# The divided dense MLP, with the transfers of one expert tile put behind the splits on GpSimd

## The chip, the cores and the metric

The kernel runs on one core of one Trainium2 chip. The metric is the device time of one execution in microseconds (us). The engines are TensorE (PE in the rows; PEld is its weight load), VectorE (DVE), ScalarE (ACT), GpSimd (POOL) and SyncE, which only issues transfers (SPq). The median of three runs of the kernel before is 266.68 us, from 265.09 to 266.83.

## The reference, cut to what matters

Four sequences of 512 tokens, 128 wide. The input is normalised; an attention layer with a gate, a state recurrence and a dense MLP works on it, and beside it a mixture of eight experts, of which each token takes two. Both are added to the input.

```python
xn = _layernorm(x)
# layer A, per sequence
a = layernorm(xn, ln1)
attn = windowed_attn(a)                       # 16 heads of 8, windows of 32
y = scan(s = A*s + (a @ B_w + a @ W_u)) @ C_w
x1 = xn + g * attn + (1 - g) * y
xa = x1 + gelu(layernorm(x1, ln2) @ mlp_W1 + mlp_b1) @ mlp_W2 + mlp_b2
# layer B, all 2048 tokens: top 2 of 8 experts
eo[e] = gelu((xhat * exp_ln_w[e] + exp_ln_b[e]) @ w1[e] + b1[e]) @ w2[e] + b2[e]
xb = ln_stats(sum_k weight_k * eo[selected_k]) * out_ln_w + out_ln_b
out = x + xa + xb
```

All matrix products are float32. The dense MLP widens 128 to 512 and back (four chunks of 128); an expert does the same.

## The kernel before, in words

Routing comes first: tokens are sorted into 39 expert tiles of 128 rows. Then the four sequences are worked through one after the other by `attend(b, beside)`, which exists once on each engine. A phase b has twelve numbered places, and `beside(n)` at place n does as many expert steps as `PLAN[b][n]` says. An expert step t is, on TensorE, the transpose of tile t+2, the first layer of tile t+1 (into bank S0 or S1) and the second layer of tile t (into bank EO); on ScalarE a scaled copy and four GELUs; on VectorE `finish(t)`, which adds the bias to EO and writes `eo`; on GpSimd one gather of the rows of tile t+8 (line 506) and one scatter of tile t's results to DRAM (line 513). SyncE loads the experts' weights, one packet of 579 KB a tile, into a ring of six.

In every phase places 0 to 3 lie ahead of the attention loop, 4 to 11 behind it. The loop runs over eight chunks c: TensorE makes the scores (line 828), VectorE shifts and subtracts the maximum (1144 to 1151), ScalarE takes the exponential, VectorE transposes (1157), GpSimd masks and divides the result over two windows in `split(b, c)` (470), TensorE multiplies with V into bank OV (788). TensorE's program puts the product of the split n = c-3 behind the scores of chunk c. After the loop VectorE takes the reciprocals of the denominators (1162) and scales (1165), TensorE projects (778 into GC), VectorE mixes gate and recurrence (1174 to 1179), forms the second layer norm (1182 to 1196), and TensorE transposes the normalised rows (875) to ScalarE, which writes `hT`.

The dense MLP of phase b-1 is done in phase b: `mlp1(b-1)` (line 895, four products into banks GA and GB, with four GELUs on ScalarE, line 665) behind place 5, and `mlp2(b-1)` (902, a bias row and 16 products into bank OV) behind place 7. VectorE's `sum_up` (1215) adds it behind place 7. The last phase has nothing left to follow it, so it does its own MLP also, at places 9 and 10.

The experts' results come back at the end. SyncE waits until every scatter has landed (401) and issues eight loads of 256 KB (404), two for each sequence, sequence 0 first. ScalarE scales the first half of them in `weigh(0)` when the loads of sequences 0 and 1 are in, and the second half in `weigh(1)` when all are in (658), both between its last copy of `yS` and its table load for GELU, so ahead of the last `hT` and the last four GELUs. VectorE's `combine(0)` (1235) stands in its program at place 6 of the last phase, ahead of the second layer norm's last step; `combine(1)` stands at place 8. GpSimd takes a power for each half (537, 539), ScalarE normalises the halves (700) behind the last GELUs, VectorE finishes and SyncE stores.

GpSimd's program of a phase before the change is: places 0 to 3, eight splits, `add_y` (481), places 4 and 5, `norm2` (461), places 6 to 11. In the last phase PLAN gives 1, 2, 2 and 1 steps at places 0 to 3, and none after. The step at place 3 of the last phase is that of tile 38, the last of all.

Of the kernel before, what the change touches and what calls it, by code (L numbers as in the profile page):

```python
# [16 lines left out]
P = 128  # L17
# [53 lines left out]
AHEAD = 2  # L71
PLAN = ((0, 0, 0, 0, 3, 2, 2, 1, 1, 1, 1, 1),
# [3 lines left out]
HALF = T * P  # L76
ROWS = K * HALF + 1
# [35 lines left out]
def program(nc, x_d, const_d, vec_d, row_d, wqkv_d, wo_d, wug_d, bw_d, cw_d, m1_d, m2_d,  # L113
# [5 lines left out]
    with ctx:  # L119
# [219 lines left out]
        def sequences(attend, step, start=lambda n: None, end=lambda n: None):  # L339
# [13 lines left out]
            for b in range(NB):  # L353
                attend(b, lambda n: beside(b, n))

        def he_before(b, n):


            return min(NT, sum(map(sum, PLAN[:b])) + sum(PLAN[b][:n]) - AHEAD + 1)
# [61 lines left out]
        def _(pool):  # L421
# [63 lines left out]
            def attend(b, beside):  # L485
                for n in range(4):
                    beside(n)
                for c in range(NCH):
                    split(b, c)
                if b:  # L490
                    add_y(b)
                else:
                    for t in range(2, RING):
                        gather(t)
                    pool.wait_ge(oid_ready, 1)
                for n in range(4, 6):
                    beside(n)
                norm2(b)
                for n in range(6, STEPS):
                    beside(n)  # L500
# [42 lines left out]
        def _(act):  # L543
# [51 lines left out]
            def attend(b, beside):  # L595
# [42 lines left out]
                for n in range(4, 6):  # L638
                    beside(n)
                if b:  # L640
                    mlp(b - 1, [GA, GB, GA, GB])
                for n in range(6, 9):
# [4 lines left out]
                beside(9)  # L647
                if b == NB - 1:
                    mlp(b, [GA, GB, GC, GA])
                for n in range(10, STEPS):  # L650
# [56 lines left out]
        def _(pe):  # L707
# [84 lines left out]
            def attend(b, beside):  # L792
                pe.wait_ge(xa_ready, b + 1)
                need(pe, act_gelu, FC * (b - 1))
                need(pe, act_hT, b)
                mm(GA[:, :], wqkv[:, 0:D], xa[:, :], start=True, stop=True).then_inc(pe_q, 1)
                mm(GB[:, :], wqkv[:, D:2 * D], xa[:, :], start=True, stop=True).then_inc(pe_k, 1)
                if b:
# [22 lines left out]
                for c in range(NCH + 3):  # L821
                    if c < NCH:

                        pe.wait_ge(dve_sub, NCH * b + c + 1)
                        for k in range(2):
                            j = 2 * c + k
                            for m in range(4):
                                last = mm(S[c % 2][m * W:(m + 1) * W, k * 256:(k + 1) * 256],  # L828
                                          qT[:, j * W:(j + 1) * W], kx[:, m, :, j * W:(j + 2) * W],
                                          start=True, stop=True)  # L830
                        last.then_inc(pe_scores, 1)
                    if c == 3:
                        pe.wait_ge(dve_scan, b + 2)
# [5 lines left out]
                        last.then_inc(pe_y, 1)  # L839
                        need(pe, dve_acc, b - 1)  # L840
                    if c >= 3:
# [13 lines left out]
                last.then_inc(pe_pv, 1)  # L855
                pe.wait_ge(dve_sub, NCH * b + NCH + 2)
                beside(4)
                pe.wait_ge(dve_rden, 2 * b + 1)
# [5 lines left out]
                beside(5)  # L864
                if b:
                    mlp1(b - 1, [GA, GB, GA, GB])
                for n in range(6, 8):
                    beside(n)
                if b:
                    pe.wait_ge(dve_oT, 2 * b + 2)  # L870
                    mlp2(b - 1)
                beside(8)
                pe.wait_ge(dve_h, b + 1)
# [3 lines left out]
                beside(9)  # L877
                if b == NB - 1:
                    mlp1(b, [GA, GB, GC, GA])
                beside(10)  # L880
                if b == NB - 1:
                    pe.wait_ge(dve_acc, b)
                    mlp2(b)
                beside(11)

            def mlp1(b, banks):
                pe.wait_ge(act_hT, b + 1)
                for c in range(FC):
                    if c == 0:
                        pe.wait_ge(act_y, min(b + 3, NB + 1))  # L890
                    if c == 1 and b + 1 < NB:
                        pe.wait_ge(dve_rden, 2 * b + 4)
                    if banks[c] in banks[:c]:
                        pe.wait_ge(act_gelu, FC * b + banks.index(banks[c]) + 1)
                    mm(banks[c][:, :], m1[:, c * P:(c + 1) * P], hT[:, :], start=True, stop=True).then_inc(pe_mlp1, 1)  # L895

            def mlp2(b):
                bias_row(OV[:, :], R_M2)
                for c in range(FC):
                    pe.wait_ge(act_gelu, FC * b + c + 1)  # L900
                    for t in range(TB):
                        last = mm(OV[:, t * P:(t + 1) * P], gT[:, c, t * P:(t + 1) * P], m2[:, c, :],  # L902
                                  start=False, stop=(c == FC - 1), skip_group_check=True)
                last.then_inc(pe_mlp2, 1)

# [40 lines left out]
        def _(v):  # L946
# [147 lines left out]
            def attend(b, beside):  # L1094
# [37 lines left out]
                for c in range(NCH + 1):  # L1132
# [21 lines left out]
                    if c >= 1:  # L1154
                        i = c - 1
                        v.wait_ge(act_exp, NCH * b + i + 1)
                        v.transpose(pS[:, 2 * i:2 * i + 2, :, :].rearrange("p a g q -> p (a g q)"),  # L1157
                                    pr[:, i % 2, :]).then_inc(dve_pT, 1)
                for h in range(2):
                    q = slice(h * SEQ // 2, (h + 1) * SEQ // 2)  # L1160
# [38 lines left out]
                beside(7)  # L1199
                if b:  # L1200
                    sum_up(b - 1)
                beside(8)
# [7 lines left out]
            def sum_up(b):  # L1210
                v.wait_ge(pe_mlp2, b + 1)
                v.wait_ge(xh_out[b], 16 * K)
                if b == 0:
                    v.wait_ge(xh_gap, 16)
                tt(acc[:, bass.ds(b * TB, TB), :], tok3(OV[:, :]), tok3(mix[:, 0, :]), ALU.add
                   ).then_inc(dve_acc, 1)
# [110 lines left out]
```

## Time and profile before

| | us |
|---|---|
| median of three runs | 266.68 |
| the profiled execution | 266.36 |
| its span (first to last instruction) | 264.5 |
| TensorE matmul busy | 199.6 (75%) |
| VectorE busy | 176.5 (67%) |
| ScalarE busy | 153.9 (58%) |
| GpSimd busy | 141.3 (53%) |
| mean granted TensorE clock | 0.923 |

Times in rows are us from the start of the span. In a row of the timeline stand its start, how long its instructions took, the engine, the line, what it writes and reads, and in square brackets how long the engine had been idle and what ended that.

### The profile page before, as it was taken

The page shows a single profiled execution, that of the slowest core. Times are in us where ns is not written, and L with a number is a line of the kernel's source. Part 1 is how long each engine was busy: PE and PEld are TensorE (multiplying, and loading weights), DVE is VectorE, ACT ScalarE, POOL GpSimd, SP SyncE. Part 2 cuts the span into 40 slices and gives each one's busy share as a digit, 9 for nine tenths or more (in the row PEclk, how much of TensorE's full clock was granted, in tenths as well). Part 3 has the DMA queues.
Part 4 walks back from the last instruction along what each step waited for, and adds up shares of the span by engine and source line. Part 5 has one row for each costly group of instructions (what it writes and reads, how often), then busy time and mean ns, then how long its engine had stood idle before and what let it go on. Part 6 is the DMA issues. An engine that isn't in the chain of part 4 may idle for free.

```text
span 264.5 us, 6027 instructions
## 1 busy us (share of the span) xinstructions
PE 199.6 (75%) x2151; PEld 150.5 (57%) x2151; DVE 176.5 (67%) x506; ACT 153.9 (58%) x378; POOL 141.3 (53%) x142
## 2 busy tenths in 40 slices
PE   0087117967999997769999988789999959689920
PEld 0054003537999694339798774376997935347610
DVE  3848999973562389787521589966234389969954
ACT  1077992266668794244737892346477843483761
POOL 1140004887787778894647776876543446821230
PEclk9999757975999999998999999979999999979995
DMA  6773003921489967002578875006576006500022
GB/s 201 205 211 107 0 0 109 374 84 50 140 251 377 323 203 245 14 2 64 169 219 225 254 229 165 2 12 203 135 211 203 20 22 188 143 2 0 1 79 79
DMA packets 23023, 36.55 MB, mean 138 GB/s; under 512 B 2833, under 2 KB 16498, under 8 KB 22994
## 3 DMA queue, kind: packets, MB, share of 16 engines
q1 hardware_dynamic: 20498, 31.06, 37.8%
q0 software_dynamic: 2496, 5.12, 6.7%
q8 instruction: 17, 0.28, 0.4%
q14 instruction: 12, 0.10, 0.1%
HBM read 30.46 MB, written 5.70 MB: 137 GB/s over the span
## 4 chain that ended last, share of the span: by engine, by line
PE 45%; DVE 37%; POOL 5%; issue 5%; ACT 3%; DMA 2%; POOLq 0%; SPq 0%; ACTq 0%; DVEq 0%
PE S L919 13%; PE EO L930 12%; DVE smax L1146 5%; DVE sc L1151 4%; DVE S L1144 3%; DVE pS L1157 3%; PE OV L902 3%; POOL pT L470 2%; PE XT L911 2%; DVE pT L1065 2%; DMA x<-in_x 2%; DVE comb L1235 2%; PE GA L895 1%; POOL expert_rows L513 1%; DVE states L1130 1%
## 5 line engine op out<-in xcount | busy, mean ns | idle before, releaser
L513 POOL DMA_INDIRECT expert_rows<-eo,oid x39 | 43.7, 1121 | 32.9 <-DVE eo L1222 26.8
L506 POOL DMA_INDIRECT xg<-token_rows,gid x39 | 39.3, 1009 | 37.4 <-DVE gid L1076 23.0
L675 ACT ACTIVATE heT<-S,pk 128x128 f32<-128x128 f32 x156 | 44.7, 376 | 11.3 <-PE S L919 10.8
L470 POOL TENSOR_TENSOR pT<-pS,const 128x512 f32<-128x512 f32 x32 | 40.5, 1274 | 11.1 <-DVE pS L1157 11.1
L1222 DVE TENSOR_TENSOR eo<-EO,pk 128x128 f32<-128x128 f32 x39 | 11.3, 291 | 50.5 <-PE EO L930 45.7
L919 PE MATMUL S<-xeT,pk 128*128 128x128 f32 x312 | 44.7, 290 | 0.0
L930 PE MATMUL EO<-pk,heT 128*128 128x128 f32 x312 | 42.8, 282 | 0.7 <-DVE eo L1222 0.7
L919 PEld LDWEIGHTS S<-xeT,pk 128*128 128x128 f32 x312 | 41.1, 205 | 1.7 <-issue 1.4
L930 PEld LDWEIGHTS EO<-pk,heT 128*128 128x128 f32 x312 | 39.5, 198 | 1.1 <-ACT heT L675 0.6
L828 PE MATMUL S<-kx,qT 128*32 128x256 f32 x512 | 34.0, 390 | 7.5 <-DVE sc L1151 5.8
L631 ACT ACTIVATE pr<-sc 128x256 f32<-128x256 f32 x32 | 13.4, 418 | 43.8 <-DVE sc L1151 43.8
L685 ACT ACTIVATE xeT<-XT,pk 128x128 f32<-128x128 f32 x39 | 18.2, 467 | 17.3 <-PE XT L911 15.8
L828 PEld LDWEIGHTS S<-kx,qT 128*32 128x32 f32 x512 | 14.9, 112 | 18.4 <-DVE sc L1151 9.6
L788 PE MATMUL OV<-pT,vx 128*32 128x64 f32 (+1 forms) x512 | 15.1, 243 | 12.8 <-POOL pT L470 12.7
L788 PEld LDWEIGHTS OV<-pT,vx 128*32 128x32 f32 x512 | 10.0, 122 | 25.9 <-POOL pT L470 25.5
L610 ACT ACTIVATE kx<-kT,const 128x512 f32<-128x512 f32 x31 | 19.9, 715 | 0.0
L902 PEld LDWEIGHTS OV<-m,gT 128*128 128x128 f32 x128 | 14.9, 192 | 0.8 <-issue 0.7
L902 PE MATMUL OV<-m,gT 128*128 128x128 f32 x128 | 14.9, 275 | 0.0
L1146 DVE TENSOR_REDUCE smax<-S 128x8 f32<-128x256 f32 x32 | 13.6, 424 | 1.1
L1151 DVE TENSOR_TENSOR sc<-S,smax 128x256 f32<-128x256 f32 x32 | 13.6, 424 | 1.1
L1157 DVE STREAM_TRANSPOSE pS<-pr 128x256 f32<-128x256 f32 x32 | 13.9, 435 | 0.5
L1111 DVE TENSOR_SCALAR kx<-kT,const 128x512 f32<-128x512 f32 x33 | 13.8, 487 | 0.0
(194 smaller groups left out, 326.8 us busy)
## 6 DMA issues: line engine op xcount, KB each, us to landing
pk<-in_pk SPq DMA_DIRECT2D x39, 579.0 KB, 5.4
token_rows<-xhat SPq DMA_DIRECT2D x8, 256.0 KB, 3.6
pk<-expert_rows SPq DMA_DIRECT2D x8, 256.0 KB, 5.2
x<-in_x SPq DMA_DIRECT2D x4, 256.0 KB, 3.9
xg<-token_rows,gid POOLq DMA_INDIRECT x39, 3.8
expert_rows<-eo,oid POOLq DMA_INDIRECT x39, 4.6
m<-in_m SPq DMA_DIRECT2D x2, 256.0 KB, 3.7
out<-comb SPq DMA_DIRECT2D x1, 512.0 KB, 3.0
```

The source lines that it names most:

```text
L470: pool.tensor_tensor(pT[:, k, :, :, :].rearrange("p a g s q -> p (a g) s q"), pS[:, k, :, :].rearrange("p a g q -> p (a g) q").unsqueeze(2 ...
L506: pool.indirect_dma_start(xg[:, u, :], None, xh_d, bass.IndirectOffsetOnAxis(ap=gid[:, t:t + 1], axis=0)).then_inc(row_in[u], 16)
L513: pool.indirect_dma_start(es_d, bass.IndirectOffsetOnAxis(ap=oid[:, t:t + 1], axis=0), eo[:, u, :], None).then_inc(row_out[u], 16)
L675: ins = act.activation(heT[:, u, c * P:(c + 1) * P], S[u][:, c * P:(c + 1) * P], ACT.Gelu, bias=pk[:, b1 + c:b1 + c + 1])
L788: last = mm(OV[g * W:(g + 1) * W, kb * W:(kb + n) * W], vx[:, kb, g * W:(g + 1) * W], rhs, start=first, stop=(kb == NBLK - 1), skip_group_ ...
L828: last = mm(S[c % 2][m * W:(m + 1) * W, k * 256:(k + 1) * 256], qT[:, j * W:(j + 1) * W], kx[:, m, :, j * W:(j + 2) * W], start=True, stop ...
L902: last = mm(OV[:, t * P:(t + 1) * P], gT[:, c, t * P:(t + 1) * P], m2[:, c, :], start=False, stop=(c == FC - 1), skip_group_check=True)
L919: last = mm(S[u][:, c * P:(c + 1) * P], pk[:, w + c * P:w + (c + 1) * P], xeT[:, u, :], start=True, stop=True)
L930: last = mm(EO[:, 0:P], heT[:, u, c * P:(c + 1) * P], pk[:, w + c * P:w + (c + 1) * P], start=(c == 0), stop=(c == FC - 1))
L1146: v.tensor_reduce(smax[:, c % 2, :], own, AX_X, ALU.max).then_inc(dve_max, 1)
L1151: tt(sc[:, c % 2, :].rearrange("p (u k) -> p u k", u=8), own, smax[:, c % 2, :].unsqueeze(2).to_broadcast([P, 8, W]), ALU.subtract).then_i ...
L1157: v.transpose(pS[:, 2 * i:2 * i + 2, :, :].rearrange("p a g q -> p (a g q)"), pr[:, i % 2, :]).then_inc(dve_pT, 1)
```

## The change

`mlp1(b)` moves into phase b itself, behind place 9 in every phase (banks GA, GB, GC, GB), with its GELUs. `mlp2` is cut into its four chunks. In phases 1 to 3 the chunks of phase b-1 stand in TensorE's attention loop, behind the scores of c = 1 and 2 and in the rounds c = 8 and 9, and write bank EO; the last phase's own go to OV at the end as before. `sum_up(b-1)` moves on VectorE to the place between the loop's last transpose and the reciprocals. TensorE waits for it ahead of place 4. PLAN gives one step from place 11 to place 7 in phases 0, 1 and 2. On GpSimd the step of place 3 is issued behind the eight splits, in every phase; in phase 0 that place has none.

```diff
-PLAN = ((0, 0, 0, 0, 3, 2, 2, 1, 1, 1, 1, 1),
-        (1, 1, 1, 1, 1, 1, 1, 1, 1, 1, 1, 1),
-        (1, 1, 1, 1, 1, 1, 1, 1, 1, 1, 0, 1),
+PLAN = ((0, 0, 0, 0, 3, 2, 2, 2, 1, 1, 1, 0),
+        (1, 1, 1, 1, 1, 1, 1, 2, 1, 1, 1, 0),
+        (1, 1, 1, 1, 1, 1, 1, 2, 1, 1, 0, 0),
         (1, 2, 2, 1, 0, 0, 0, 0, 0, 0, 0, 0))
+MLP2_AT = (1, 2, 8, 9)
# GpSimd
             def attend(b, beside):
-                for n in range(4):
+                for n in range(3):
                     beside(n)
                 for c in range(NCH):
                     split(b, c)
+                beside(3)
# ScalarE
-                if b:
-                    mlp(b - 1, [GA, GB, GA, GB])
...
                 beside(9)
-                if b == NB - 1:
-                    mlp(b, [GA, GB, GC, GA])
+                mlp(b, [GA, GB, GC, GB])
# TensorE, start of a phase
-                need(pe, act_gelu, FC * (b - 1))
+                need(pe, act_gelu, FC * (b - 1) + 1)
                 need(pe, act_hT, b)
                 mm(GA[:, :], wqkv[:, 0:D], ...)
+                need(pe, act_gelu, FC * b)
                 mm(GB[:, :], wqkv[:, D:2 * D], ...)
# TensorE, loop over c, behind the scores
+                    if b and c in MLP2_AT:
+                        if c == MLP2_AT[0]:
+                            need(pe, dve_eo, eo_before(b, 4))
+                        mlp2(b - 1, MLP2_AT.index(c), EO)
...
-                        need(pe, dve_acc, b - 1)
# TensorE, behind the loop
+                need(pe, dve_acc, b)
                 beside(4)
...
-                if b:
-                    mlp1(b - 1, [GA, GB, GA, GB])
...
-                if b:
-                    pe.wait_ge(dve_oT, 2 * b + 2)
-                    mlp2(b - 1)
...
                 beside(9)
-                if b == NB - 1:
-                    mlp1(b, [GA, GB, GC, GA])
+                mlp1(b, [GA, GB, GC, GB])
                 beside(10)
                 if b == NB - 1:
-                    pe.wait_ge(dve_acc, b)
-                    mlp2(b)
+                    for c in range(FC):
+                        mlp2(b, c, OV)
# VectorE
+                if b:
+                    sum_up(b - 1)
                 for h in range(2):
                     ... (reciprocals)
...
                 beside(7)
-                if b:
-                    sum_up(b - 1)
```

## Rows read from the trace of the kernel before

**Rows 1.** The page, part 4: shares of the chain that ended last

```profile
PE 45%; DVE 37%; POOL 5%; issue 5%; ACT 3%; DMA 2%; POOLq 0%; SPq 0%; ACTq 0%; DVEq 0%
```

**Rows 2.** Timeline of TensorE between the loops of phases 1 and 2

```profile
124.82 1.02 PE L895 MATMUL GA<-hT,m 128*128 128x512 f32 x2
...
128.45 0.27 PE L911 MATMUL XT<-const,xg 128*128 128x128 f32 x1
...
132.24 0.38 PE L765 MATMUL OV<-rowp,sel 96*128 96x512 bf16 x1
...
136.03 0.27 PE L911 MATMUL XT<-const,xg 128*128 128x128 f32 x1
```

**Rows 3.** Timeline of GpSimd ahead of the loop of phase 1

```profile
103.90 0.98 POOL L506 DMA_INDIRECT xg<-token_rows,gid  x1 [0.30 <-issue]
...
106.19 3.74 POOL L470 TENSOR_TENSOR pT<-pS,const 128x512 f32<-128x512 f32 x3
```

**Rows 4.** Timeline of VectorE in the same loop, its one idle stretch

```profile
108.77 0.43 DVE L1144 COPY_PREDICATED S<-const,S 128x256 f32<-128x256 int32 x1 [1.17 <-PE S L828]
```

**Rows 5.** Timeline of TensorE in the loop of phase 2

```profile
160.42 1.07 PE L828 MATMUL S<-kx,qT 128*32 128x256 f32 x16 [0.93 <-DVE sc L1151]
161.68 1.07 PE L828 MATMUL S<-kx,qT 128*32 128x256 f32 x16 [0.18 <-DVE sc L1151]
...
163.90 1.05 PE L828 MATMUL S<-kx,qT 128*32 128x256 f32 x16
...
172.93 0.66 PE L788 MATMUL OV<-pT,vx 128*32 128x64 f32 x16 [1.15 <-POOL pT L470]
```

**Rows 6.** Timeline of VectorE in the loop of phase 2: chunk 4 begins

```profile
165.08 0.40 DVE L1144 COPY_PREDICATED S<-const,S 128x256 f32<-128x256 int32 x1
```

**Rows 7.** Timeline of TensorE in phase 0, behind the loop

```profile
75.19 1.13 PE L930 MATMUL EO<-pk,heT 128*128 128x128 f32 x8 [0.23 <-DVE eo L1222]
```

**Rows 8.** Busy time by stretch: PE, PEld, DVE, ACT, POOL; then granted clock, DMA, GB/s

```profile
30.00:34.00 4.00, 0.00 (x0) 0.00 (x0) 3.73 (x12) 4.00 (x8) 0.00 (x0) 0.50 0.00 0
...
118.40:122.00 3.60, 3.60 (x20) 3.59 (x19) 2.51 (x3) 1.60 (x5) 1.65 (x2) 0.56 0.07 18
```

**Rows 9.** Timeline of GpSimd, then of SyncE's queue: last scatter, the loads behind it

```profile
216.08 1.63 POOL L513 DMA_INDIRECT expert_rows<-eo,oid  x1 [2.18 <-DVE eo L1222]
...
219.13 6.15 SPq L404 DMA_DIRECT2D pk<-expert_rows  x8
```

**Rows 10.** Line 404: the fourth and the eighth of the loads, with landing

```profile
L404 SPq DMA_DIRECT2D pk<-expert_rows x1: 507/507/507, 220.7 to 220.7; - x1
...
DMA to landing us min/median/max: 5.5/5.5/5.5
...
L404 SPq DMA_DIRECT2D pk<-expert_rows x1: 696/696/696, 224.6 to 224.6; - x1
...
DMA to landing us min/median/max: 6.1/6.1/6.1
```

**Rows 11.** Timeline of GpSimd: the last two splits of the last phase

```profile
229.48 2.50 POOL L470 TENSOR_TENSOR pT<-pS,const 128x512 f32<-128x512 f32 x2 [0.32 <-DVE pS L1157]
```

**Rows 12.** Timeline of ScalarE at the end

```profile
229.88 4.77 ACT L658 ACTIVATE pk<-pk,gw 128x128 f32<-128x128 f32 x16
234.67 1.28 ACT L590 ACT_TABLE_LOAD   x1
...
244.47 0.78 ACT L645 ACTIVATE hT<-GC,vec 128x512 f32<-128x512 f32 x1 [3.77 <-PE GC L875]
...
249.63 3.17 ACT L700 ACTIVATE comb<-comb,nmr,rstd 128x128 f32<-128x128 f32 x8
255.41 3.19 ACT L700 ACTIVATE comb<-comb,nmr,rstd 128x128 f32<-128x128 f32 x8 [2.62 <-POOL nmr L539]
```

**Rows 13.** Timeline of VectorE at the end

```profile
240.51 2.18 DVE L1235 SCALAR_TENSOR_TENSOR comb<-pk,gw 128x128 f32<-128x128 f32 x8
...
246.37 0.69 DVE L1215 TENSOR_TENSOR xhat<-OV,mix 128x512 f32<-128x512 f32 x1
```

More of the change, by code:

```diff
@@ L354, in sequences, with eo_before @@
                 attend(b, lambda n: beside(b, n))
+        def eo_before(b, n):
+            return min(NT, sum(map(sum, PLAN[:b])) + sum(PLAN[b][:n]) - AHEAD)
         def he_before(b, n):
@@ L864, in attend @@
                 beside(5)
-                if b:
-                    mlp1(b - 1, [GA, GB, GA, GB])
-                for n in range(6, 8):
+                for n in range(6, 9):
                     beside(n)
-                if b:
-                    pe.wait_ge(dve_oT, 2 * b + 2)
-                    mlp2(b - 1)
-                beside(8)
                 pe.wait_ge(dve_h, b + 1)
@@ L887, in mlp1 @@
                 pe.wait_ge(act_hT, b + 1)
+                pe.wait_ge(act_y, b + 2)
+                pe.wait_ge(dve_rden, 2 * b + 2)
                 for c in range(FC):
[L889 to L892, printed above, removed]
                     if banks[c] in banks[:c]:
@@ L895, in mlp1, with mlp2 @@
                     mm(banks[c][:, :], m1[:, c * P:(c + 1) * P], hT[:, :], start=True, stop=True).then_inc(pe_mlp1, 1)
[L897 to L904, printed above, removed]
+            def mlp2(b, c, out):
+                if c == 0:
+                    bias_row(out[:, :], R_M2)
+                pe.wait_ge(act_gelu, FC * b + c + 1)
+                for t in range(TB):
+                    last = mm(out[:, t * P:(t + 1) * P], gT[:, c, t * P:(t + 1) * P], m2[:, c, :],
+                              start=False, stop=(c == FC - 1), skip_group_check=True)
+                if c == FC - 1:
+                    last.then_inc(pe_mlp2, 1)
             def rows_T(t):
@@ L1214, in sum_up @@
                     v.wait_ge(xh_gap, 16)
-                tt(acc[:, bass.ds(b * TB, TB), :], tok3(OV[:, :]), tok3(mix[:, 0, :]), ALU.add
+                tt(acc[:, bass.ds(b * TB, TB), :], tok3((EO if b < NB - 1 else OV)[:, :]), tok3(mix[:, 0, :]), ALU.add
                    ).then_inc(dve_acc, 1)
```

## The prediction

> **What bounds the kernel now.** I read the page's chain first, then the chain in order of time, then the timeline of each engine through one phase and through the end. The chain is TensorE for 45% and VectorE for 37% of the span [rows 1], and the two alternate. Between two attention loops TensorE runs its expert steps and dense products with hardly a gap, so whatever is added there or taken away counts fully. Inside the loops VectorE sets the pace, and TensorE has gaps. At the end VectorE, GpSimd and ScalarE hand over to each other, and TensorE is hardly on the path. One more hold: ahead of the loop of phase 1 GpSimd is behind, its first split starts only at 106.19, straight behind a gather and a scatter [rows 3], and VectorE stands idle for 1.17 us [rows 4]. In phases 2 and 3 its splits are on time.
>
> **Part 1, TensorE between the loops.** mlp1 takes 128.45 - 124.82 = 3.63 us, mlp2 136.03 - 132.24 = 3.79 [rows 2]. There are three stretches: 0 to 1, 1 to 2, 2 to 3. mlp1(0) is new in the first (+3.6); in the other two mlp1(b) takes the place of mlp1(b-1), which changes nothing; mlp1(2) leaves the end, where it was hidden. mlp2(0) and mlp2(1) leave the second and third: -7.6. mlp2(2) leaves the end, hidden too. The second use of GB behind its GELU costs what the second use of GA costs now. The query and key products wait for the GELUs of the same phase only a tenth; the last GELU ends as the query product does.
>
> **Part 2, the hold of phase 1.** A gather and a scatter together take 106.19 - 103.90 + 0.30 = 2.6 us of GpSimd [rows 3]. The pair moved behind the splits, and the 3.6 us later loop, bring the first split in time: -1.2 [rows 4]. In phases 2 and 3 the same move gains nothing, since nothing waited. What was queued behind the splits is late by 2.6: `add_y`, the gather of a tile six steps ahead of its use, and `norm2`, which had waited longer than that. From the loop of phase 1 to that of phase 2 GpSimd has twelve pairs of 2.6 and two small operations of some 1.2, about 34 us. The loop of phase 1 ends at about 118 and chunk 4 of phase 2 starts at 165 [rows 6]; less mlp2 that still leaves some 40. It stays ahead, and I take nothing.
>
> **Part 3, mlp2 in the loops.** A bias row and eight products are 3.79 - 3 x 0.89 = 1.1 us, the next eight 0.89 (3.57 over four chunks). In phase 2 the gaps ahead of the scores of c = 2 and 3 are 0.93 and 0.18 [rows 5]. So 2.0 of work against 1.1 of gaps: the scores of chunk 4 start at 163.90 now, end some 0.1 before VectorE takes them at 165.08 [rows 5, 6], and will end about 0.7 late. From there TensorE has room again in every chunk, so the loop is 0.7 longer, once per phase; in phase 3, where VectorE enters the loop later against TensorE and the first chunk of mlp2 is wholly hidden, 0.6. Together +2.0. The chunks at c = 8 and 9 fall into TensorE's waits for the splits, 0.7 and 1.15 [rows 5]: nothing. Bounds: 0 if the scores are never late; 3 x 3.8 = 11.4 if no chunk is hidden. The row of the gap is the nearest, so 2.0. `sum_up` (0.7 [rows 13]) goes ahead of the reciprocals, where VectorE afterwards waits for the last product anyway: hidden, and -0.7 at the end.
>
> **Part 4, the clock behind the loops.** Between 118.4 and 122.0 the granted clock is 0.56, so mostly the lower level of 1.2 GHz [rows 8]; before it fell TensorE was in the gappy end of the loop. The two late chunks fill that end. It costs (1 - 0.56) x 3.6 = 1.6 us. If the clock stays at 2.4 GHz, 1.2 of that come back in phase 1 and 0.5 in phase 2, where the fall lies earlier and `oT` comes to be last: -1.7. Bounds: -1.7, and +0.5 if the chunks themselves run at 1.2 GHz. I take -1.7.
>
> **Part 5, a short wait behind the loop.** mlp1(b-1) stood between places 5 and 6. Without it the step of place 7 wants EO while VectorE is in the second norm. Phase 0 has this order now and waits 0.23 [rows 7]. There two steps stood between the projection and that wait, in phases 1 and 2 it is one less, so I take 0.4 each: +0.8 (0 to 1.8).
>
> **Part 6, the last scatter.** This is where the move on GpSimd costs. In the last phase the step behind the splits is that of tile 38, and SyncE loads nothing back before its scatter has landed. Now it is issued at 216.08, and the first of eight loads at 219.13 [rows 9], of which 0.65 is that scatter's longer duration. The fourth load lands at 220.7 + 5.5 = 226.2, the eighth at 224.6 + 6.1 = 230.7 [rows 10], and ScalarE takes them at 229.88 without waiting [rows 12]. Behind the splits, which end at 231.95 [rows 11], the scatter starts at 232.1, the loads at 234.5, all 15.4 later. The fourth lands at 241.6, the eighth at 246.1. The slack was 12: `combine(0)` starts at 240.5 [rows 13] and needs eight scalings, 2.4 us, first. So:
> - VectorE: `weigh(0)` 241.6 to 244.0, combine 3.5 late, `sum_up` gone: the second half's power comes 2.8 late.
> - ScalarE: `weigh(1)` 246.1 to 248.5, table load and first GELU 1.5 [rows 12], so 250.0; then `hT`, mlp1(3) and four GELUs, from 244.5 to 249.7 now [rows 12], 5.25: 255.3. Then the sixteen normalisations, 6.36 [rows 12]: 261.6, against 258.6 now: 3.0 late.
> - TensorE will have stood idle from 236 to 247 but for the transposes. After such a wait its clock is low: 0.50 between 30 and 34, where it did nothing [rows 8]. At 1.2 GHz for as long as behind the loop of phase 1, about 3.2 us of (1 - 0.56) x 3.6 / 0.5, mlp1(3) takes 1.6 more, with a start that is not sharp 1.7; bounds 0 and 3.4 (all of mlp1 at half the clock). ScalarE waits for each product.
>
> The end is 3.0 + 1.7 = 4.7 late, between 2.8 and 6.4. The lower bound is VectorE's chain alone: the last four issues took 224.6 - 220.7 = 3.9 where the three before took 1.6 [rows 9, 10], and were they as quick and the clock high, ScalarE's chain would be 1.2 late.
>
> The Trainium skill ("TensorE: Matmul & The Clock Gate", "What's actually happening") calls the lower clock the state after an idle stretch and puts the ramp at under 1% of a typical span; as an estimate from it, at most 2.6 us here where rows 8 allow 3.4. By that the end would be at most 5.6 late. The stretch without work in rows 8 agrees on the low clock.
>
> The last scatter itself took 1.63 against 0.98 of others [rows 3, 9], in a stretch in which VectorE ran its scan; behind the splits I take 0.98. The Trainium skill ("SBUF — State Buffer", "Who interferes with whom") says VectorE in a two-port mode locks GpSimd out until it is done; by that the scatter could again be 1.6 long behind the splits, beside reciprocals, and the end 0.7 later still. No run here shows which of the two it is.
>
> **Sum.** 3.6 - 7.6 - 1.2 + 2.0 - 1.7 + 0.8 + 4.7 = +0.6. The span goes from 264.5 to 265.1; the profiled execution took 266.36, 1.9 more than its span, so 267.0. The median of the runs shown, 266.68, is 0.3 above that execution. What the loops give and what the end takes nearly cancel.
>
> **Rivals.**
> 1. Faster: the end costs only VectorE's 2.8, because the last four loads are issued quickly and the clock is up for mlp1(3). Then +0.6 - 1.9 = -1.3, 265.1; where the loops take the chunks for nothing besides, -3.3, 263.1. For it: the loop of phase 3 has more room [rows 5], and the slow issues are only four [rows 10]. Against it: 15.4 of delay meets 12 of slack, whatever the clock does. Chance 0.25, half of it below 264.0.
> 2. Slower, by one mechanism: the clock falls while the late chunks run. At 1.2 GHz the two take 3.6 instead of 1.8, VectorE waits in `sum_up` for them, and everything behind comes 2.0 later in each of three phases; and the -1.7 is gone: +0.6 + 6.0 + 1.7 = +8.3, 274.7. Two phases make 271.8, one 269.2; from two phases on it decides. For it: the clock had fallen when the product of 172.93 ran, 0.66 for 16 narrow products [rows 5], more than in the rounds before it. Against it: the extra work comes before that point. Chance 0.15.
> 3. Slower at the end alone: all of mlp1(3) at 1.2 GHz, and the scatter slow: +0.6 + 1.7 + 0.7 = +3.0, 269.4; with early chunks that cost 1.0 a phase instead of 0.7, 270.3. Chance 0.15.
> 4. The move on GpSimd does not do what it says: in phase 1 something else holds the first products, and the 1.2 stays: 268.2. Chance 0.05, inside the band of no change.
>
> **Numbers.** A measurement of this kernel can tell about 1% from no change, so 264.0 and 269.35 are the bounds. Forecast 0.4, rivals 0.25, 0.15, 0.15, 0.05. Faster: half of rival 1 and an edge of 0.04 of the forecast, 0.17. Slower: rival 2, 0.12 of rival 3 and an edge of 0.05, 0.32. Within 1%: the rest, 0.51. The range that keeps 8 in 10 leaves out rival 2's upper cases and the foot of rival 1: 263.6 to 270.8. The likeliest alone: 265 to 269.3.
>
> **What would show it.** Between the loops of phases 1 and 2 the distance from the first scores to the first scores is some 5 shorter, between phases 0 and 1 3.6 longer. In phase 1 the first split starts some tenths after the first transpose. VectorE waits for scores about 0.7 at chunk 4, in phases 1 to 3. The clock behind the loops of phases 1 to 3 reads 1.0. The first load starts 2.5 behind the last scatter, which stands behind the last split. `weigh(0)` waits for a load, `weigh(1)` too, and `hT` of phase 3 starts at `weigh(1)` plus 1.5. Between the last split and the end lie 37 us instead of 32.5. Wrong would be: waits for scores over 1.5 a phase, a low clock inside the loop, or an end that doesn't move.

## The result, and the profile after

| | before | changed |
|---|---|---|
| median on the same chip, us | 266.22 (265.09 to 266.83) | 269.37 (268.37 to 269.85) |
| the profiled execution | 266.36 | 268.37 |
| its span | 264.5 | 266.6 |
| TensorE matmul busy | 199.6 | 200.1 (75%) |
| mean granted TensorE clock | 0.923 | 0.922 |

The ratio on record is 1.0154, 95% interval 1.011 to 1.0199: slower by 1.5%. The medians of the table stand 3.15 apart, which is 1.2%. The forecast was 267.0, +0.6 on the profiled execution; the spans of the two profiled executions stand 2.1 apart. The profiled execution is the fastest of the four of the changed kernel; the others have spans of 267.3 to 268.1 at a clock of 0.905 to 0.911. So the traces show 2.1 of some 3 to 4, and the readings below explain that 2.1. The others ran at a clock that is lower on the mean; in which stretches, no trace here shows.

The page's chain of the changed kernel, against [rows 1]:

```profile
PE 45%; DVE 30%; ACT 10%; issue 5%; DMA 4%; SPq 2%; POOL 2%; ACTq 0%; DVEq 0%
```

VectorE's share fell from 37% to 30%. ScalarE's rose from 3% to 10%, and DMA with SyncE's queue from 2% to 6%: the end has changed hands.

To see where, I cut both traces at the first scores of each loop. TensorE's timeline of the changed kernel:

```profile
102.49 1.93 PE L831 MATMUL S<-kx,qT 128*32 128x256 f32 x32 [0.87 <-ACT heT L677]
...
156.35 1.93 PE L831 MATMUL S<-kx,qT 128*32 128x256 f32 x32 [0.87 <-ACT heT L677]
...
158.44 1.05 PE L900 MATMUL EO<-m,gT 128*128 128x128 f32 x8
...
171.80 1.16 PE L900 MATMUL EO<-m,gT 128*128 128x128 f32 x8
...
177.99 0.71 PE L780 MATMUL GC<-wo,oT 128*128 128x128 f32 x4 [0.81 <-DVE oT L1166]
...
183.92 1.13 PE L929 MATMUL EO<-pk,heT 128*128 128x128 f32 x8 [0.37 <-DVE eo L1221]
...
211.00 1.93 PE L831 MATMUL S<-kx,qT 128*32 128x256 f32 x32
```

Those scores start at 40.98, 100.01, 157.56 and 213.86 before, at 41.37, 102.49, 156.35 and 211.00 after. The differences:

| stretch | before | after | measured | forecast |
|---|---|---|---|---|
| start to phase 0 | 41.0 | 41.4 | +0.4 | 0 |
| phase 0 to 1 | 59.0 | 61.1 | +2.1 | +3.6 |
| phase 1 to 2 | 57.55 | 53.86 | -3.7 | -5.1 |
| phase 2 to 3 | 56.30 | 54.65 | -1.65 | -3.2 |
| phase 3 to the end | 50.64 | 55.6 | +5.0 | +5.3 |

The forecast column is the sum of the prediction's parts by stretch (-3.8 -1.2 +0.7 -1.2 +0.4 is the -5.1). The two middle stretches gave 2.9 less than forecast; the first took 1.5 less than forecast.

**The middle stretches, cut once more** at the end of the loop's second `oT`. VectorE's timeline of the changed kernel in the loop of phase 2 and behind it:

```profile
162.66 0.43 DVE L1143 COPY_PREDICATED S<-const,S 128x256 f32<-128x256 int32 x1 [0.32 <-PE S L831]
...
164.86 0.43 DVE L1143 COPY_PREDICATED S<-const,S 128x256 f32<-128x256 int32 x1 [0.50 <-PE S L831]
...
172.99 0.69 DVE L1214 TENSOR_TENSOR xhat<-EO,mix 128x512 f32<-128x512 f32 x1 [1.09 <-PE EO L900]
173.60 1.75 DVE L1163 RECIPROCAL rden<-GC 128x256 f32<-128x256 f32 x1
...
177.50 0.42 DVE L1166 TENSOR_TENSOR oT<-OV,rden 128x256 f32<-128x256 f32 x1
```

In phase 2 that `oT` starts 177.50 - 156.35 = 21.15 behind the first scores. Before, it started at 177.23, 19.67 behind them. That is 1.5 later, where 0.7 was forecast. In phase 1 it is 21.16 against 20.66, 0.5 later where -1.2 + 0.7 = -0.5 was forecast. The early chunks cost 0.32 + 0.50 in waits, about as forecast. The third row is what was not: VectorE, in `sum_up`, waits 1.09 for the chunk of c = 9, and only then takes its first reciprocal, 173.60 to 175.35. TensorE's last product with V, for which VectorE waited 1.35 before, ends here at 173.97 + 0.49 = 174.46. So `oT` is 0.9 later than that product would allow. So much for the loops, 1.0 and 0.8 worse than forecast; the other 0.4 and 0.8 were lost behind them.

The end of the changed kernel. SyncE's queue and ScalarE:

```profile
232.50 6.16 SPq L408 DMA_DIRECT2D pk<-expert_rows  x8
```

```profile
239.76 2.44 ACT L660 ACTIVATE pk<-pk,gw 128x128 f32<-128x128 f32 x8 [11.84 <-DMA pk<-expert_rows]
242.96 2.45 ACT L660 ACTIVATE pk<-pk,gw 128x128 f32<-128x128 f32 x8 [0.75 <-DMA pk<-expert_rows]
245.42 1.28 ACT L595 ACT_TABLE_LOAD   x1
...
246.82 0.76 ACT L648 ACTIVATE hT<-GC,vec 128x512 f32<-128x512 f32 x1
```

Against [rows 12]: there the sixteen scalings are one row without a wait, and end at 234.65. Here ScalarE waits 11.84 and 0.75, and they end at 245.41. TensorE behind them:

```profile
245.51 1.11 PE L876 MATMUL GC<-const,oT 128*128 128x128 f32 x4 [10.80 <-DVE oT L1197]
247.64 2.08 PE L893 MATMUL GA<-hT,m 128*128 128x512 f32 x2 [1.02 <-ACT hT L648]
...
251.21 1.70 PE L893 MATMUL GC<-hT,m 128*128 128x512 f32 x2
```

The product that takes 1.02 in [rows 2] takes 2.08 and 1.70: TensorE had been idle for 10.80. Windows (columns as in rows 8):

```profile
118.40:122.00 3.60, 3.38 (x68) 2.73 (x67) 2.83 (x4) 1.83 (x4) 3.15 (x4) 1.00 0.05 11
236.00:246.00 10.00, 0.49 (x3) 0.49 (x4) 6.54 (x29) 5.47 (x17) 1.04 (x1) 0.50 0.53 146
246.00:253.00 7.00, 5.98 (x10) 2.55 (x10) 6.73 (x34) 3.00 (x6) 2.60 (x2) 0.53 0.00 0
```

The granted clock behind the loop of phase 1 is 1.00 where [rows 8] has 0.56, and at the end it is 0.50 and 0.53, the lower level.

### The profile page after: what moved, and what is told of

Read it like the earlier page. It is cut to its first block, busy times and chain, and to the rows that moved or that the text cites. A ratio compares the mean times of both kernels' runs of the same rounds, so it can differ in the third digit from the quotient of the medians.

```text
span 266.6 us, 6027 instructions
## 1 busy us (share of the span) xinstructions
PE 200.1 (75%) x2151; PEld 148.6 (56%) x2151; DVE 176.7 (66%) x506; ACT 154.4 (58%) x378; POOL 141.7 (53%) x142
## 4 chain that ended last, share of the span: by engine, by line
PE 45%; DVE 30%; ACT 10%; issue 5%; DMA 4%; SPq 2%; POOL 2%; ACTq 0%; DVEq 0%
PE S L918 9%; PE EO L929 9%; PE S L831 5%; PE EO L900 4%; PE GB L893 3%; DVE smax L1145 3%; DVE sc L1150 3%; DVE rden L1163 3%; ACT heT L677 2%; ACT comb L702 2%; DVE S L1143 2%; SPq L408 2%; DVE pS L1156 2%; DMA pk<-expert_rows 2%; PE GA L893 2%
## 5 line engine op out<-in xcount | busy, mean ns | idle before, releaser
L511 POOL DMA_INDIRECT xg<-token_rows,gid x39 | 40.1, 1029 | 34.2 <-DVE gid L1075 23.0
L518 POOL DMA_INDIRECT expert_rows<-eo,oid x39 | 43.1, 1106 | 22.4 <-DVE eo L1221 14.3
L929 PE MATMUL EO<-pk,heT 128*128 128x128 f32 x312 | 41.9, 277 | 1.4 <-DVE eo L1221 1.4
L918 PE MATMUL S<-xeT,pk 128*128 128x128 f32 x312 | 42.8, 282 | 0.0
L918 PEld LDWEIGHTS S<-xeT,pk 128*128 128x128 f32 x312 | 39.4, 198 | 1.7 <-issue 1.4
L929 PEld LDWEIGHTS EO<-pk,heT 128*128 128x128 f32 x312 | 37.9, 192 | 2.3 <-issue 1.4
L790 PEld LDWEIGHTS OV<-pT,vx 128*32 128x32 f32 x512 | 9.2, 111 | 16.8 <-POOL pT L474 15.1
L790 PE MATMUL OV<-pT,vx 128*32 128x64 f32 (+1 forms) x512 | 13.8, 227 | 6.3 <-POOL pT L474 6.2
L900 PE MATMUL EO<-m,gT 128*128 128x128 f32 x96 | 13.6, 284 | 0.0
L900 PEld LDWEIGHTS EO<-m,gT 128*128 128x128 f32 x96 | 11.9, 191 | 2.8 <-issue 2.5
```

The source lines that it names most:

```text
L511: pool.indirect_dma_start(xg[:, u, :], None, xh_d, bass.IndirectOffsetOnAxis(ap=gid[:, t:t + 1], axis=0)).then_inc(row_in[u], 16)
L518: pool.indirect_dma_start(es_d, bass.IndirectOffsetOnAxis(ap=oid[:, t:t + 1], axis=0), eo[:, u, :], None).then_inc(row_out[u], 16)
L790: last = mm(OV[g * W:(g + 1) * W, kb * W:(kb + n) * W], vx[:, kb, g * W:(g + 1) * W], rhs, start=first, stop=(kb == NBLK - 1), skip_group_ ...
L900: last = mm(out[:, t * P:(t + 1) * P], gT[:, c, t * P:(t + 1) * P], m2[:, c, :], start=False, stop=(c == FC - 1), skip_group_check=True)
L918: last = mm(S[u][:, c * P:(c + 1) * P], pk[:, w + c * P:w + (c + 1) * P], xeT[:, u, :], start=True, stop=True)
L929: last = mm(EO[:, 0:P], heT[:, u, c * P:(c + 1) * P], pk[:, w + c * P:w + (c + 1) * P], start=(c == 0), stop=(c == FC - 1))
```

## The experiments

In all that follow, stretches are named by their two ends (first scores to first scores, as in the table above); ratios are to the kernel before on the same chip. The runs lie on different chips, so what one kernel gains on another is read from the ratios and from the stretches, not from the medians. A stretch is that of one profiled execution.

### The last scatter alone

The theory: the 5.0 at the end are the scatter of tile 38 behind the splits, and its loads. The last phase gets its old order back, the other phases keep the new one.

```diff
-                for n in range(3):
+                for n in range(4 if b == NB - 1 else 3):
                     beside(n)
                 for c in range(NCH):
                     split(b, c)
-                beside(3)
+                if b < NB - 1:
+                    beside(3)
```

> The changed kernel, but in the last phase the step of place 3 is issued ahead of the splits again (phases 1 and 2 keep the move). Theory A, the end is late because SyncE's eight loads wait for the last scatter: the loads start about 3 us behind the last scatter, under the loop; ScalarE's scalings wait for nothing; from the last loop's first scores to the end it takes 50.6 + 1.5 (longer loop) - 0.7 (sum_up gone) = 51.4 us instead of 55.6, so the time falls by 4.2, from 269.4 to about 265.2. Theory B, the loops with their chunks of mlp2 and a later start make the loss: the time stays within 1 us of 269.

And the other side: only the move on GpSimd, made to the kernel before.

```diff
-                for n in range(4):
+                for n in range(3):
                     beside(n)
                 for c in range(NCH):
                     split(b, c)
+                beside(3)
```

> The kernel before, with only the move on GpSimd (the step of place 3 behind the eight splits, in every phase). Here ScalarE's four GELUs of mlp(2) also stand behind the two scalings, and TensorE's mlp2(2) and the transposes of the last norm behind those GELUs. Theory A: the table load ends at about 250, the four GELUs take till about 253.5, mlp2(2) till 254.5, so hT starts about 11 later than the 244.5 of before; less 1.2 for the hold of phase 1: 272 to 275. Theory B, the loads need no more than their 12 us of slack: 265 to 267, faster by the hold of phase 1.

And the changed kernel without the move, in any phase (`range(4)`, and no `beside(3)` behind the splits).

> The changed kernel with no move on GpSimd: the step of place 3 ahead of the splits in all phases. Theory A: in phases 1 and 2 of the changed kernel GpSimd stands idle 3.5 us before the first split, more than the 2.6 of a gather and a scatter, so the move gains nothing there once the loop is 3.6 later: the same time as with only the last scatter put back, about 265.2, within 0.5. Theory B, the hold of phase 1 comes back: 1.2 more, 266.4.

| | median, us | ratio | 1 to 2 | 2 to 3 | 3 to the end |
|---|---|---|---|---|---|
| last_scatter_back | 265.63 | 1.0041 (1.0011 to 1.0071) | 53.87 | 54.66 | 52.4 |
| move_alone | 275.78 | 1.0428 (1.0381 to 1.0475) | 55.20 | 55.87 | 63.8 |
| no_move | 265.60 | 1.0045 (1.0011 to 1.008) | 53.82 | 54.64 | 52.2 |

One scatter put back takes the ratio from 1.0154 to 1.0041, which is some 3.0 us, and in the traces the last stretch is 3.2 shorter (55.6 to 52.4). The theory of the end stands. The last stretch had been expected at 51.4; the 1.0 that is missing is the low clock at the end (below). GpSimd and SyncE of last_scatter_back:

```profile
212.74 1.63 POOL L519 DMA_INDIRECT expert_rows<-eo,oid  x1 [2.18 <-DVE eo L1222]
...
215.78 5.72 SPq L408 DMA_DIRECT2D pk<-expert_rows  x8
```

no_move and last_scatter_back agree in the three stretches of the table to 0.2. So in this kernel the move on GpSimd gains nothing in phases 1 and 2: GpSimd of the changed kernel is idle ahead of its first split of phase 1, and 3.47 is more than the 2.6 of the pair that was moved away:

```profile
106.97 1.27 POOL L474 TENSOR_TENSOR pT<-pS,const 128x512 f32<-128x512 f32 x1 [3.47 <-DVE pS L1156]
```

In move_alone the loop of phase 1 is not later, and there the move is worth something: 57.55 to 55.20, with the hold of 1.17 gone and the clock up behind the loop (1.00 in 118 to 122). It loses all at the end. Its ScalarE, and TensorE:

```profile
240.23 2.44 ACT L659 ACTIVATE pk<-pk,gw 128x128 f32<-128x128 f32 x8 [11.66 <-DMA pk<-expert_rows]
...
247.39 0.67 ACT L666 ACTIVATE gT<-GA,vec 128x512 f32<-128x512 f32 x1
...
257.37 0.78 ACT L646 ACTIVATE hT<-GC,vec 128x512 f32<-128x512 f32 x1 [4.74 <-PE GC L876]
```

```profile
248.12 2.08 PE L896 MATMUL GA<-hT,m 128*128 128x512 f32 x2 [10.06 <-ACT gT L666]
```

Here ScalarE's GELUs of mlp1(2) are queued behind `weigh`, and mlp1(2), mlp2(2) and `sum_up` behind them, all still in front of the last `hT`: the last stretch is 13.2 longer, where the same move costs the changed kernel 3.2 to 3.4 (55.6 against 52.4 and 52.2). So it costs about four times as much where the last phase still has the work of the phase before to do. 272 to 275 had been expected, with `hT` 11 later; it is 12.9 later, since the second half of mlp1(2), and the first of mlp2(2) behind it, run at the lower clock as well (2.08 and 1.92 for a product).

### The clock at the end

Of the 5.0 the theory puts 1.7 down to the low clock. This kernel gives TensorE useless products of the identity with a constant into bank OV (which mlp2(3) overwrites) while it waits for the last `hT`. Nothing of the result changes.

```diff
+                if b == NB - 1:
+                    for _ in range(10):
+                        mm(OV[:, :], ident, const[:, 0:512], start=True, stop=True)
                 (the transposes of the normalised rows)
                 beside(9)
+                if b == NB - 1:
+                    mm(OV[:, :], ident, const[:, 0:512], start=True, stop=True)
                 mlp1(b, [GA, GB, GC, GB])
```

> The changed kernel with 11 products of no use (identity by a constant, 128x512, into the free bank OV) on TensorE in the last phase, ten between the projection and the transposes of the norm, one behind them; the result is not touched. Theory A, mlp1(3) took 6.2 us instead of 3.6 because the clock was at its lower level after 10.8 us without work: the granted clock reads 1.0 there, mlp1 takes about 3.6, ScalarE's first normalisations start about 2.5 earlier and the end, then bound by GpSimd's second power, comes 1.8 earlier: 267.6. Theory B, ScalarE's GELUs or the loads set that pace: no change, 269.4.

267.43, ratio 1.0128 (1.0082 to 1.0175), and the last stretch is 54.4 instead of 55.6. Its TensorE:

```profile
234.18 8.75 PE L876 MATMUL OV<-const 128*128 128x512 f32 x20
...
246.81 1.12 PE L898 MATMUL GA<-hT,m 128*128 128x512 f32 x2 [0.77 <-ACT hT L648]
```

The product is back at 1.12, and mlp1(3) takes 3.7 (246.81 to 250.53) instead of 6.0 (247.64 to 253.60). The last stretch is only 1.2 shorter, for one reason on VectorE and GpSimd: ScalarE's last eight normalisations wait 1.36 for the power of the second half. Nor is all of the 1.2 the clock's: ScalarE's second scaling starts 31.50 behind the first scores here and 31.96 in the changed kernel, so its loads landed 0.5 sooner. In the time the gain is not shown: the ratios differ by 0.7 us and their intervals overlap. The prediction had taken 1.7.

```profile
255.85 3.18 ACT L702 ACTIVATE comb<-comb,nmr,rstd 128x128 f32<-128x128 f32 x8 [1.36 <-POOL nmr L544]
```

### The late chunks and `sum_up`

The theory of the missing 1.4 and 1.6 in the middle: `sum_up` stands ahead of the reciprocals and waits for the last chunk. From last_scatter_back, `sum_up` is put behind the first reciprocal:

```diff
-                if b:
-                    sum_up(b - 1)
                 for h in range(2):
                     v.reciprocal(...)
+                    if b and h == 0:
+                        sum_up(b - 1)
```

> The changed kernel with the last scatter ahead of the last phase's splits, and sum_up on VectorE one instruction later, behind the first reciprocal. Theory A: in the changed kernel VectorE waits 1.1 us in sum_up for the last chunk of mlp2 and then runs it (0.6), while the first reciprocal (1.7) could run; behind it both are hidden, so oT comes about 0.85 earlier in each of phases 1 to 3: 265.6 - 2.5 = 263.1. Theory B, the products with V set oT and the step of place 4 now waits for sum_up instead: 265.6, no change.

263.49, ratio 0.9957 (0.9919 to 0.9995): the stretches are 53.64, 54.45 and 50.5, so 0.2, 0.2 and 1.9 shorter. I had expected 0.85 in each. Its VectorE in phase 2, and TensorE behind it:

```profile
171.00 1.72 DVE L1162 RECIPROCAL rden<-GC 128x256 f32<-128x256 f32 x1
172.64 0.63 DVE L1215 TENSOR_TENSOR xhat<-EO,mix 128x512 f32<-128x512 f32 x1
...
173.96 0.42 DVE L1167 TENSOR_TENSOR oT<-OV,rden 128x256 f32<-128x256 f32 x1 [0.70 <-PE OV L791]
...
176.08 0.42 DVE L1167 TENSOR_TENSOR oT<-OV,rden 128x256 f32<-128x256 f32 x1
```

```profile
182.52 1.13 PE L930 MATMUL EO<-pk,heT 128*128 128x128 f32 x8 [0.39 <-DVE eo L1222]
184.93 1.13 PE L930 MATMUL EO<-pk,heT 128*128 128x128 f32 x8 [0.27 <-DVE eo L1222]
```

The wait in `sum_up` is gone, and the second `oT` starts 176.08 - 155.51 = 20.57 behind the first scores instead of 21.15. That is 0.6 and not 0.85, since VectorE now waits 0.70 for the last product with V, which itself follows GpSimd's last split. And 0.4 of the 0.6 is given back behind the loop, 0.27 of it in a second wait for EO, which the changed kernel hasn't: in sum_up_later VectorE has that `eo` queued behind a wait of 1.03 for GpSimd's `norm2`. In the last phase 1.9 came back; 1.1 of them are mlp1(3) with a shorter stretch at the lower clock (5.1 long, 6.2 in last_scatter_back), and 0.8 is what was expected. So `sum_up` was the loss inside the loops, but in the middle phases its removal is mostly taken by what is late next; in the last phase, where VectorE's chain is the path, it counts in full.

From there the chunk of c = 2 goes to c = 7, so that one early chunk stays:

```diff
-MLP2_AT = (1, 2, 8, 9)
+MLP2_AT = (1, 7, 8, 9)
```

> As sum_up_later, and the second chunk of mlp2 in round c = 7 instead of c = 2. Theory A: the two early chunks make the scores of chunk 4 late (VectorE idle 0.1 and 0.5 in phase 3, more in 1 and 2); with only one early chunk VectorE waits for no scores, 0.6 less in each of three phases: 261.3. Theory B, three late chunks (3 x 0.98 us against gaps of 0.3, 0.7, 1.2 and 0.4) push the products with V and the row sums, and give it back: 263 or more.

262.59, ratio 0.9874 (0.9795 to 0.9953); the stretches 52.71 and 53.47, 0.93 and 0.98 shorter. The interval overlaps that of sum_up_later, so the gain is read from the traces. VectorE's waits for scores are gone, and in `sum_up` it waits 0.17 for EO. So the second early chunk had cost 0.9 to 1.0 a phase, where Part 3 had 0.7. The last stretch is 51.4 against 50.5, although mlp1(3) starts 0.5 sooner behind the first scores (31.88 against 32.41): in this execution mlp1(3) takes 6.55 (241.46 to 248.01), in that of sum_up_later 5.14, because the clock came back later.

### The clock, and everything together

last_scatter_back with seven useless products ahead of the last transposes and one behind them (again into OV, and nothing of the result changes):

> The changed kernel with the last scatter ahead of the last phase's splits, and eight products of no use on TensorE in the last phase (seven ahead of the norm's transposes, one behind). Theory A: mlp1(2) and mlp2(2) were not free to take out of the end, they had kept the clock up; with the loads hidden mlp1(3) still takes 6.2 us at the lower clock; kept up, it takes 3.6 and the end, then bound by GpSimd's second power, comes 1.8 earlier: 265.6 - 1.8 = 263.8. Theory B, the low clock cost the end only while the loads were late: 265.6.

264.64, ratio 0.9995 (0.9956 to 1.0033). The last stretch is 50.9 against 52.4. So the low clock cost 1.5 also with the loads hidden; in the time it is 1.2 by the ratios, with intervals that overlap. In last_scatter_back TensorE waits 7.48 and then runs mlp1(3) at the lower level:

```profile
241.70 1.12 PE L877 MATMUL GC<-const,oT 128*128 128x128 f32 x4 [7.48 <-DVE oT L1198]
243.69 2.07 PE L894 MATMUL GA<-hT,m 128*128 128x512 f32 x2 [0.87 <-ACT hT L649]
```

It is the absence of mlp1(2) and mlp2(2) from the last phase that lets it fall: they were hidden in time, yet kept the clock up. In the kernel before they fill that place, and the granted clock reads 1.00 from 236 to 254.

The last kernel is chunk_at_7 with those eight products.

> As chunk_at_7, with the eight products of no use of clock_up_hidden_loads. If the three gains are of different places and add up: 261.3 - 1.8 = 259.5, 2% under the kernel before (265.2 on the chip of the first experiments). If they hide each other, 261 or more.

261.39 (260.35 to 262.12), ratio 0.9859 (0.9805 to 0.9913): 1.4% faster than the kernel before, with stretches of 52.72, 53.54 and 49.6. It beats both kernels. If the three gains added up, 259.5 had been expected, and 261 or more if they hide each other: they do so in part. One part is in the rows: 1.1 of what sum_up_later gained at the end was a shorter mlp1(3), and useless products give the same thing. Against chunk_at_7 its last stretch is 1.8 shorter, but the two intervals overlap widely, and the times don't show that it is the faster of the two.

### The chunks' price, in the kernel before

To see what chunks cost without the rest of the change, useless products are put in the loops of the kernel before, into EO, in phases 1 to 3. Nothing of the result changes.

```diff
+                    if b and c in (8, 9):          # or (1, 2)
+                        need(pe, dve_eo, ...)
+                        for _ in range(8):
+                            mm(EO[:, 0:P], ident, const[:, 0:P], start=True, stop=True)
```

> The kernel before with 16 products of no use (identity by a constant, 128x128, into bank EO) on TensorE in the rounds c = 8 and 9 of the loops of phases 1 to 3, eight in each. Part 4 of the prediction alone. Theory A: the clock stays at 2.4 GHz behind the loops; from first scores to first scores phase 1 to 2 falls from 57.55 by 1.2 to 56.3, phase 2 to 3 from 56.3 by 0.5 to 55.8; the time falls by 1.5 to 2. Theory B, the clock falls all the same, or the products with V come later by what the filler takes: no gain or a loss of up to 1.

> The same filler in the rounds c = 1 and 2, behind the scores. Part 3 alone: 16 products take 1.78 us, the gaps are 1.11 and chunk 4 has 0.1 to spare. Theory A: about 0.5 longer in phase 2 (first scores to first scores of the next 56.3 to 56.8) and 0.3 at most in phase 3, nothing in phase 1, where VectorE waits 1.17 for GpSimd's first split at just that chunk: the time rises by about 0.8. Theory B, the products go into the gaps for nothing: no change. Theory C, they delay each chunk: 1.8 a phase.

268.83, ratio 1.0179 (1.0095 to 1.0264), and 270.62, ratio 1.0246 (1.0166 to 1.0326). Both were twice the real dose, by my mistake: a real chunk has four products, each of which shows as two records. The rows of late_filler_alone, beside the x8 of 171.80 above, show it:

```profile
168.31 2.05 PE L835 MATMUL EO<-const 128*128 128x128 f32 x16
```

Read as a double dose they still tell one thing: late chunks stop being free. Stretch 1 to 2 is 57.65 (before 57.55) though the clock behind the loop is 1.00. The same two with `range(4)`:

> As late_filler_alone with four products a round, 8 in all: the size of the real chunks, 0.98 us a round (the eight of before were 1.98). Theory A: the clock stays up behind the loops and nothing is pushed: first scores to first scores 57.55 to 56.5 and 56.3 to 55.8, the time 1 to 1.5 below the kernel before. Theory B: the last products with V still come later than VectorE's reciprocal, so what the clock gives is taken back: within 0.5 of before.

> As early_filler_alone with four products a round, 1.98 us together for the loop against gaps of 1.11 in phase 2. Theory A: chunk 4 of phase 2 is 0.7 late, that of phase 3 0.5, that of phase 1 none or 0.5, since VectorE waits 1.17 for GpSimd's split at that chunk: 0.7 on 56.3 and 0.5 at the end, 1.2 in all or up to 1.7. Theory C: more than 1 a phase.

| | median, us | ratio | 1 to 2 | 2 to 3 | 3 to the end |
|---|---|---|---|---|---|
| late_filler_half | 265.10 | 0.9987 (0.995 to 1.0025) | 56.28 | 55.71 | 51.4 |
| early_filler_half | 266.91 | 1.0053 (1.0029 to 1.0078) | 57.14 | 56.60 | 51.8 |

The windows behind the loop of phase 1, late_filler_half and then early_filler_half:

```profile
118.00:122.00 4.00, 3.96 (x34) 3.73 (x33) 3.22 (x6) 2.29 (x8) 2.38 (x3) 1.00 0.29 40
```

```profile
118.00:122.00 4.00, 4.00 (x43) 3.89 (x36) 2.64 (x4) 1.60 (x5) 1.96 (x2) 0.61 0.09 20
```

Late chunks of the right size shorten the two middle stretches by 1.3 and 0.6, as Part 4 had it (1.2 and 0.5), and hold the clock at 1.00; early chunks leave it low in phase 1 (0.61). The comparison rests on the one trace of the kernel before, and there is a rival to it: the clock does not always fall. In all ten traces with late products it stays at 1.00 behind the loops of phases 1 and 2. In the four without them it falls behind that of phase 1 in three, behind that of phase 2 in two; in move_alone it stays up behind both. So late chunks cost nothing as long as nothing on VectorE waits for them ahead of the reciprocals. In the changed kernel `sum_up` does. Over the whole kernel the gain of the late ones is not seen in the time (the interval holds 1); 1 to 1.5 had been expected. In the trace the last stretch is 0.7 longer. The early ones cost 1.4, the 0.5% of the ratio, but not as 0.7 a phase: -0.4 in phase 1, where the hold of [rows 4] covers them, +0.3 in phase 2, where the clock stays up in this trace (Part 4 gave 0.5 for that), +1.1 in the last stretch. Both last stretches grew where the clock was low. In late_filler_half it reads 0.51 from 214.4 to 216.4, inside the last loop, and the scores of two chunks take 3.40 from 214.87 on, where the kernel before needs 1.07 for each; its next splits wait 0.88 and 0.79 instead of 0.3. In early_filler_half it reads 0.50 from 234.0 to 240.0, over mlp1(2), which takes 5.3 (237.24 to 242.55) instead of 3.7. In the kernel before it is low from 231 to 234, ahead of mlp1(2). Nothing here shows that the filler causes either.

## Where the prediction was right, and where it was wrong

267.0 was forecast and the median is 269.37, inside the range that was given, but the likeliest class was no change, and the kernel is slower by more than 1%. Rival 3 has 269.4, nearly the median, but not by its mechanism: the scatter was not slow, and the end came later by 4.2 behind the last split, less than the 4.7 forecast. Part by part:

- **Part 1, right in its products, wrong in "where it was hidden".** mlp1(0) takes 3.6, mlp2 gone from between the loops is 3.8. But "mlp1(2) leaves the end, where it was hidden" and the same of mlp2(2) priced them at nothing. They held TensorE's clock up: without them it falls even with the loads hidden (52.4 against 50.9 with filler). The first stretch gave +2.1 instead of +3.6. From the projection of phase 0 to the first scores of phase 1 it is 100.01 - 67.21 = 32.8 before and 102.49 - 66.36 = 36.1 after, +3.3; the other -1.2 lies ahead of that, in code that the change doesn't touch, where the low clock ended sooner in this execution (0.94 in 64.5 to 67.0, and 0.51 in 64.0 to 67.0 before). It isn't the change's, and other executions need not have it: one reason why the medians differ by more than the traces. chunk_at_7, whose clock falls and comes back behind this loop as in the kernel before, has 62.7 for the whole stretch, 3.7 more than the 59.0. So the +3.6 was right, and the +2.1 was luck for the forecast.
- **Part 2, right on the hold, wrong on who lifts it.** The first split of phase 1 is in time, and no_move shows that the 3.6 later loop does it alone; move_alone shows that without the later loop the move does it too. Rival 4 (the 1.2 stays) is out as to its price, but the move on GpSimd does indeed nothing for the changed kernel.
- **Part 3, right on the early chunks** (0.32 + 0.50 of waits against 0.7; chunk_at_7 gives 0.93 and 0.98 back, though only one of the two was moved). **Wrong on the late ones with `sum_up`: "hidden".** This is the step that failed inside the loops. I had taken it that VectorE waits for the last product anyway, and had not asked whether what was put in that wait fits: from the end of the chunk at 172.96 to the end of the product at 174.46 there is 1.5, and `sum_up` and a reciprocal are 0.6 and 1.75. It costs 0.9, and sum_up_later gives 0.6 of it back inside the loop. Rival 2 named this same wait in `sum_up`, but with a low clock as its reason and 2.0 a phase as its price; the clock is 1.00 and the wait is there.
- **Part 4, right in the size.** The clock is 1.00 behind the loops of phases 1 and 2, and late_filler_half measures the gain at 1.3 and 0.6, against one trace of the kernel before.
- **Part 5, too small.** The waits for EO are 0.37, as taken; behind the loop 0.4 and 0.8 more than forecast were lost. In phase 2 TensorE's rows show part of it: the product that waits for EO and the one of the next step start 0.53 and 0.1 late, and the query and key products together take 1.91 (194.78 to 196.69) instead of 1.72, now that they stand straight behind the GELUs' products. The 0.5 that Part 4 gives phase 2 is counted in this part of the stretch, but in the kernel before the low clock ended at about the second `oT` (0.50, then 0.84, and 1.00 from 177.6). The rest stays open.
- **Part 6, the largest term, right in its chain; its sizes are off by about 1 and partly cancel.** Load 2.4 behind the scatter, `weigh(0)` 9.8 behind the last split (9.65), `weigh(1)` 13.0 behind it (14.15), so 1.1 sooner than taken, `hT` 1.4 behind the end of that, mlp1(3) 2.4 longer (1.7 taken, 3.4 bound), so 0.7 more than taken, the end 36.7 behind the last split (37.25, and 32.5 before). That the sum came within 0.6 is in part luck. The scatter took 1.00 beside a reciprocal, so the 0.7 held against it did not come. VectorE's rival (+2.8 alone) is out. The Trainium skill ("TensorE: Matmul & The Clock Gate", "What's actually happening") puts the ramp at under 1% of a typical span, an estimate of 2.6 here. For this one ramp the trace agrees: mlp1(3) goes from 3.5 to 6.0.

Summed by stretch, 0.4 + 2.1 - 3.7 - 1.65 + 5.0 = 2.1 against 3.6 - 5.1 - 3.2 + 5.3 = 0.6. Without the 1.2 of chance in the first stretch the miss would have been near 3. What remains of it is `sum_up` and its wait in the loops, and Part 5 behind them.

## What to carry to other kernels

When a step is moved behind others, look for its last instance: here all but one scatter could wait, and the one of the last phase gates the loads of the end. Work that is hidden in time on TensorE can still be what keeps its clock up; when it goes, price the next product behind the gap at the lower level. And where work is put into a wait, measure the wait from the moment at which the work's own inputs are there, not from where the wait begins.

## What the runs showed of the hardware

- A float32 product shows as two matmul records: x8 in 1.16 us (171.80) is four products of 128x128, and x16 in 2.05 (late_filler_alone) is eight. Counting records as products doubled the dose of two runs.
- After idle stretches of 10.80 and of 7.48 us the next transposes took 1.11 and 1.12 for four records, where all_together, with TensorE kept busy, has 0.66, and mlp1(3) took 6.0 and 6.2 instead of 3.7.
- The last scatter took 1.00 us behind the splits and 1.63 in the stretch of the scan (212.74 in last_scatter_back). The reciprocal that VectorE ran at the same time didn't slow it:

```profile
229.62 1.75 DVE L1163 RECIPROCAL rden<-GC 128x256 f32<-128x256 f32 x1
230.08 1.00 POOL L518 DMA_INDIRECT expert_rows<-eo,oid  x1 [0.15 <-issue]
```
